# A post-norm decoder layer: input buffers lent to two late units, an earlier place for the maxima, two scratch copies, and clears moved to GpSimd

## The diff under test

- The input split of A1 is written to `x1t16[:, 1]` and that of B7 to `xt16`, both free at that time; no unit is late any more, and all code for late units goes.
- Each DRAM scratch has two copies, used in turn. A spill waits for the stacks of two units back instead of one.
- SyncE's order in a slot: spills and first stacks of unit s+2 come first, then the second stacks of the next unit where two of a kind follow each other, then the maxima of unit s+1, then what is left. For A1 and A2 ScalarE issues the key blocks and the maxima.
- The turning of the rows of A1 to A7 moves from the second quarter of a slot (t = 1) to the last (t = 3).
- The clear of `k_block["A"]` and three clears of B's operands move from VectorE to GpSimd; two clears for A go behind the first projections. GpSimd clears as 32-bit words, and clears B's operands after its first slots.
- The output bias is projected at the end of slot 0; the split of the experts' weights and the load of `wo` come one slot later, the load of the experts' weights two.

```diff
+BY_SCALAR = (1, 2)
+def turn_at(u):
+    needed_now = u[0] == "B" or unit(SLOT[u] + 3) == ("B", u[1])
+    return 1 if needed_now else 3
...
+        def in16(a, n):
+            if (a, n) == ("A", 1):
+                return x1t16[:, 1]
+            if (a, n) == ("B", NG - 1):
+                return xt16[:]
+            return (xt16 if a == "A" else ct16)[:]
...
-        scratch = {p + a: nc.dram_tensor("scratch_" + p + a, [3, P, G], F16).ap() for p in "qk" for a in "AB"}
+        scratch = {p + a: [nc.dram_tensor(f"scratch_{p}{a}{k}", [3, P, G], F16).ap() for k in range(2)]
+                   for p in "qk" for a in "AB"}
...
             def free_scratch(a, n):
-                if n > 0:
-                    sp.wait_ge(scores_stacked[a], STACK[a] * n)
-                    sp.wait_ge(t_stacked[a], STACK[a] * n)
+                if n > 1:
+                    sp.wait_ge(scores_stacked[a], STACK[a] * (n - 1))
+                    sp.wait_ge(t_stacked[a], STACK[a] * (n - 1))
...
                 if after:
                     load_input(*after)
+                if w:
+                    a, n = w
+                    free_scratch(a, n)
+                    if a == "A":
+                        spill(a, n, "q")
+                        spill(a, n, "k")
+                        if n == 0:
+                            sp.wait_ge(zeroed[a], ZERO_FILLS[a])
+                        stack_for_scores(a, n, "q")
+                        if n not in BY_SCALAR:
+                            stack_for_scores(a, n, "k")
+                    else:
+                        spill(a, n, "k")
+                        if n == 0:
+                            sp.wait_ge(zeroed[a], ZERO_FILLS[a])
+                            sp.wait_ge(cleared, CLEARED)
+                        stack_for_scores(a, n, "k")
+                        spill(a, n, "q")
                 if u and v and u[0] == v[0]:
                     stack_for_t(*v, "q")
                     stack_for_t(*v, "k")
-                if late(s + 2) and v:
+                if v and not (v[0] == "A" and v[1] in BY_SCALAR):
                     maxima(*v)
-                if w:
-                    a, n = w
-                    first, second = ("q", "k") if a == "A" else ("k", "q")
-                    free_scratch(a, n)
-                    spill(a, n, first)
-                    if n == 0:
-                        sp.wait_ge(zeroed[a], ZERO_FILLS[a])
-                    stack_for_scores(a, n, first)
-                    spill(a, n, second)
-                    stack_for_scores(a, n, second)
-                    if not (v and v[0] == a):
-                        stack_for_t(a, n, first)
-                        stack_for_t(a, n, second)
-                if v and not late(s + 2):
-                    maxima(*v)
+                if w and a == "B":
+                    stack_for_scores(a, n, "q")
+                if w and not (v and v[0] == a):
+                    stack_for_t(a, n, "q")
+                    stack_for_t(a, n, "k")
...
+            def send_key_blocks(a, n):
+                act.wait_ge(scores_written[a], 8 * n)
+                act.wait_ge(spilled["k" + a], 32 * n + 32)
+                src = scratch["k" + a][n % 2].rearrange("s (d r g) t -> r (s d) g t", r=HEADS_IN[a], d=DH)
+                for r in range(HEADS_IN[a]):
+                    rows = slice(FIRST[a] + r, FIRST[a] + 3 * DH * HEADS_IN[a], HEADS_IN[a])
+                    act.dma_start(k_block[a][rows, r], src[r]).then_inc(scores_stacked[a], 16)
+
+            def send_maxima(a, n):
+                act.wait_ge(max_t_ready[a], n + 1)
+                act.wait_ge(t_written[a], 8 * n)
+                row = q_block[a][MAX_ROW[a]:MAX_ROW[a] + 1].rearrange("p r g t -> p (r g) t")
+                act.dma_start(row, neg_max_t[a][:]).then_inc(max_stacked[a], 16)
...
-                if late(s + 2):
-                    input_lo(*w)
-                elif after and not late(s + 3):
+                if after:
                     input_lo(*after)
...
+            def clear(buf, done):
+                pool.memset(buf.bitcast(U32), 0).then_inc(done, 1)
+
+            clear(k_block["A"][:], zeroed["A"])
             pool.memset(v_block["A"][:], 0.0).then_inc(zeroed["A"], 1)
-            pool.memset(q_block["A"][:], 0.0).then_inc(zeroed["A"], 1)
+            clear(q_block["A"][:], zeroed["A"])
...
+            slot(-2)
+            clear(q_block["B"][:], cleared)
+            slot(-1)
+            pool.wait_ge(in_split["A"], 3)
+            clear(k_block["B"][S:P], cleared)
...
+                if v and v[0] == "A" and v[1] in BY_SCALAR:
+                    send_maxima("A", v[1])
+                if w and w[0] == "A" and w[1] in BY_SCALAR:
+                    send_key_blocks("A", w[1])
...
-            dve.memset(k_block["A"][:], 0.0).then_inc(zeroed["A"], 1)
-            dve.memset(q_rows["A"][96:128], 0.0).then_inc(zeroed["A"], 1)
-            dve.memset(k_rows["A"][96:128], 1.0).then_inc(zeroed["A"], 1)
             dve.wait_ge(w_hi_ready, 1)
             weight_lo(raw_b[:, W_QA:W_QB], W_QA, W_QB)
             dve.wait_ge(in_hi["A"], 1)
             dve.tensor_tensor(xt16[:, 1, :], xt[:], xt16[:, 0, :], ALU.subtract).then_inc(in_split["A"], 1)
             slot(-2)
+            dve.memset(q_rows["A"][96:128], 0.0).then_inc(zeroed["A"], 1)
+            dve.memset(k_rows["A"][96:128], 1.0).then_inc(zeroed["A"], 1)
             dve.wait_ge(first_in, 32)
             dve.tensor_copy(ident16[:], ident[:]).then_inc(ident_ready, 1)
-            dve.memset(k_block["B"][S:P], 0.0).then_inc(zeroed["B"], 1)
-            dve.memset(q_rows["B"][96:128], 0.0).then_inc(zeroed["B"], 1)
-            dve.memset(k_rows["B"][96:128], 1.0).then_inc(zeroed["B"], 1)
```

More of the change, by code:

```diff
@@ L11 @@
 F16 = mybir.dt.float16
+U32 = mybir.dt.uint32
 AX_X = mybir.AxisListType.X
@@ L47 @@
 STACK = {"A": 16 + 16 * 4, "B": 16 + 16 * 2}
-ZERO_FILLS = {"A": 5, "B": 8}
+ZERO_FILLS = {"A": 5, "B": 4}
+CLEARED = 5
+BY_SCALAR = (1, 2)
+def turn_at(u):
+    needed_now = u[0] == "B" or unit(SLOT[u] + 3) == ("B", u[1])
+    return 1 if needed_now else 3
 LEAD = 3
@@ L74, in values_at @@
     return i - 1 if same else i - 2
[L77 to L82, removed]
 def experts_at(s):
@@ L245, in spill @@
                 step, low = (1, 2) if part == "q" else (2, 1)
-                slots = scratch[part + a].rearrange("s p t -> p s t")
+                slots = scratch[part + a][n % 2].rearrange("s p t -> p s t")
                 sp.wait_ge(hi_ready[a], count)
@@ L251, in spill, with stack_rows, stack_blocks @@
                 sp.dma_start(slots[:, low], split[part + a][:, 1]).then_inc(spilled[part + a], 16)
-            def stack_rows(a, part):
+            def stack_rows(a, n, part):
                 rows, done = (q_rows, scores_stacked) if part == "q" else (k_rows, t_stacked)
                 n_r, first = HEADS_IN[a], FIRST[a]
-                src = scratch[part + a].rearrange("s (e g) t -> (s e) g t", g=H // n_r)
+                src = scratch[part + a][n % 2].rearrange("s (e g) t -> (s e) g t", g=H // n_r)
                 sp.dma_start(rows[a][first:first + 3 * DH * n_r], src).then_inc(done[a], 16)
-            def stack_blocks(a, part):
+            def stack_blocks(a, n, part):
                 blocks, done = (q_block, t_stacked) if part == "q" else (k_block, scores_stacked)
                 n_r, first = HEADS_IN[a], FIRST[a]
-                src = scratch[part + a].rearrange("s (d r g) t -> r (s d) g t", r=n_r, d=DH)
+                src = scratch[part + a][n % 2].rearrange("s (d r g) t -> r (s d) g t", r=n_r, d=DH)
                 for r in range(n_r):
@@ L273, in stack_for_scores @@
                 if part == "q":
-                    stack_rows(a, "q")
+                    stack_rows(a, n, "q")
                 else:
-                    stack_blocks(a, "k")
+                    stack_blocks(a, n, "k")
             def stack_for_t(a, n, part):
@@ L283, in stack_for_t @@
                 if part == "q":
[L284 removed]
+                    stack_blocks(a, n, "q")
                 else:
[L286 removed]
+                    stack_rows(a, n, "k")
             def free_scratch(a, n):
[L289 to L291 removed]
+                if n > 1:
+                    sp.wait_ge(scores_stacked[a], STACK[a] * (n - 1))
+                    sp.wait_ge(t_stacked[a], STACK[a] * (n - 1))
             def maxima(a, n):
@@ L342, in _ @@
             slot(-2)
+            slot(-1)
             sp.dma_start(wo[:], weights[:, W_OA:NW]).then_inc(wo_in, 16)
+            slot(0)
             sp.dma_start(rw[:], router).then_inc(experts_in, 16)
@@ L346, in _ @@
             sp.dma_start(w2[:], weights[:, W_2:W_OA]).then_inc(experts_in, 16)
-            for s in range(FIRST_SLOT + 1, LAST_SLOT + 1):
+            for s in range(1, LAST_SLOT + 1):
                 slot(s)
@@ L357, in input_lo @@
                 pool.wait_ge(in_hi[a], n + 1)
-                source, dst = (xt, xt16) if a == "A" else (ct, ct16)
```

(119 more changed lines are left out.)

6 lines of the change are left out of this document (2 added, 4 removed).

## What the kernel has to compute

```python
# x, ctx: (64, 64, 128) float32; 16 heads of 8
x = layernorm(x + (softmax(q @ k.T * 8**-0.5) @ v) @ w_out)          # A: q, k, v from x
x = layernorm(x + causal_attention(rope(q(x)), rope(k(ctx)), v(ctx)) @ o_w.T + o_b)  # B
logits = x @ router_w                                                # experts
combine = top-2 of softmax(logits), zeros elsewhere
routed = sum_e combine[e] * (silu(x @ w1[e]) @ w2[e])
shared = sigmoid(x @ gate_w) * ((silu(x @ gate) * (x @ up)) @ down)
x = layernorm(x + routed + shared)
```

## Where the time went without the edit

| | us |
|---|---|
| time, median of 3 runs | 502.02 (501.85 to 506.1) |
| the profiled execution | 503.48 |
| its span in the profile | 501.7 |
| TensorE matmuls busy | 388.8 (78%) |
| VectorE busy | 334.3 (67%) |
| ScalarE busy | 224.6 (45%) |
| GpSimd busy | 164.3 (33%) |

### Its profile

The page is one execution under the profiler, slowest core; times in us unless marked ns, Lnnn a source line. Parts: engine busy times, 40 slices in busy tenths (PEclk is TensorE's granted clock), DMA queues, the critical chain, the costliest instruction groups (busy, mean ns, idle before and its releaser), DMA issues.

```text
span 501.7 us, 18151 instructions
## 1 busy us (share of the span) xinstructions
PE 388.8 (78%) x7780; PEld 291.3 (58%) x7780; DVE 334.3 (67%) x938; ACT 224.6 (45%) x400; POOL 164.3 (33%) x163
## 2 busy tenths in 40 slices
PE   2353639609873999999979998899989848989692
PEld 0123425506652777676758676767667537777472
DVE  6794445405551786888677867686887546858974
ACT  2201424404441656555555556556546434653430
POOL 9600052230542053235322533252443242202213
PEclk9999868868995999999998999899999988999997
DMA  5484231583247406741655165326341242100001
GB/s 154 141 254 125 67 122 49 154 174 121 65 129 169 139 16 151 176 144 34 143 156 142 34 143 153 108 68 142 96 119 39 51 106 55 36 5 2 22 1 42
DMA packets 26592, 50.75 MB, mean 101 GB/s; under 512 B 3984, under 2 KB 17040, under 8 KB 24976
## 3 DMA queue, kind: packets, MB, share of 16 engines
q1 hardware_dynamic: 26512, 49.59, 37.7%
HBM read 34.63 MB, written 14.68 MB: 98 GB/s over the span
## 4 chain that ended last, share of the span: by engine, by line
PE 58%; DVE 15%; issue 12%; DMA 6%; POOL 5%; ACT 2%; SPq 2%; POOLq 0%; DVEq 0%; ACTq 0%
PE bank L515 12%; PE bank L619 9%; PE bank L558 6%; PE bank L451 5%; PE bank L567 5%; PE bank L587 5%; PE bank L453 4%; PE bank L452 4%; DVE moe L1047 3%; DVE stats L958 2%; SPq L266 2%; PE bank L506 2%; DMA scratch_qA<-split_qA 2%; DMA scratch_kA<-split_kA 1%; PE bank L577 1%
## 5 line engine op out<-in xcount | busy, mean ns | idle before, releaser
L769 ACT ACTIVATE probs<-bank 128x512 f32<-128x512 f32 x128 | 69.5, 596 | 90.1 <-PE bank L515 88.8
L1047 DVE SCALAR_TENSOR_TENSOR moe<-bank,gate,moe 128x128 f32<-128x128 f32 x256 | 71.8, 343 | 14.0 <-PE bank L619 13.2
L619 PEld LDWEIGHTS bank<-w,act_h 128*128 128x128 f32 x576 | 72.2, 191 | 12.0 <-ACT act_h L788 5.5
L619 PE MATMUL bank<-w,act_h 128*128 128x128 f32 x576 | 75.7, 279 | 3.4 <-ACT act_h L788 3.2
L788 ACT ACTIVATE act_h<-bank 128x512 f32<-128x512 f32 x72 | 41.6, 592 | 67.9 <-PE bank L453 67.4
L935 DVE TENSOR_REDUCE neg_maxB<-bank 128x8 f16<-128x512 f32 x64 | 41.3, 689 | 44.0 <-PE bank L515 44.0
L567 PE MATMUL bank<-probs,den_ones 128*32 128x64 f32 x2048 | 56.0, 226 | 3.1 <-issue 3.1
L935 DVE TENSOR_REDUCE neg_maxA<-bank 128x8 f16<-128x512 f32 x64 | 41.0, 687 | 24.6 <-PE bank L515 24.5
L515 PE MATMUL bank<-q_blockA,k_rowsA 128*64 128x256 f16 x256 | 22.8, 304 | 35.1 <-issue 25.5
L567 PEld LDWEIGHTS bank<-probs,den_ones 128*32 128x32 f32 x2048 | 41.2, 115 | 3.9 <-issue 3.7
L515 PEld LDWEIGHTS bank<-q_blockA,k_rowsA 128*64 128x64 f16 x256 | 13.6, 120 | 46.8 <-issue 44.6
(11 more groups left out here) (161 smaller groups left out, 804.7 us busy)
## 6 DMA issues: line engine op xcount, KB each, us to landing
q_rowsA<-scratch_qA SPq DMA_DIRECT2D x8, 384.0 KB
k_blockA<-scratch_kA SPq DMA_DIRECT2D x32, 96.0 KB
q_blockA<-scratch_qA SPq DMA_DIRECT2D x32, 96.0 KB
k_rowsA<-scratch_kA SPq DMA_DIRECT2D x8, 384.0 KB
k_blockB<-scratch_kB SPq DMA_DIRECT2D x16, 192.0 KB
q_rowsB<-scratch_qB SPq DMA_DIRECT2D x8, 384.0 KB
k_rowsB<-scratch_kB SPq DMA_DIRECT2D x8, 384.0 KB
q_blockB<-scratch_qB SPq DMA_DIRECT2D x16, 192.0 KB
```

Of the source, the lines that this page charges most:

```text
L619: mm = pe.matmul(to[:, t * P:(t + 1) * P], source[:, t * P:(t + 1) * P], w2[:, e, :], start=True, stop=True)
L769: act.activation(probs[:, t % 2, half * 512:half * 512 + 512], place["t", a, n, t, half][:, :], ACT.Exp, scale=SCALE).then_inc(probs_ready ...
L1047: ins = dve.scalar_tensor_tensor(out=moe[:, n % 2, t, :], in0=place["expert", n, e][:, t * P:(t + 1) * P], scalar=gate[:, n % 2, t, column ...
```

## On the chip

| | before | after |
|---|---|---|
| time, median of 4 runs | 504.06 us (501.85 to 507.06) | 455.46 us (453.63 to 458.93) |
| span of the profiled execution | 501.7 us | 456.3 us |

What follows compares the result with a forecast made beforehand. TensorE was taken to bound the full pipeline, with the change acting mainly before 160 us. Gains of 30 us, less 6 us for transfers and under 2 us for turning, gave net about 23 us: 479 us, range 465 to 496.

Steps and rivals of the forecast that it cites:

- Clears 2 us and maxima 7 us, up to the first second scores: Start: moving three VectorE clears from ahead of the first projection gains 2 us; sending the first unit's maxima early, 7 us.
- 8 us at 67 to 75 us, where the input of B0 stood behind the layer norm: At 67 to 75 us: splitting the first B unit's input ahead of the layer norm on GpSimd gains 8 us.
- 10 of the 12.51 us at 99.33: TensorE's stall after the third unit's late projection and maxima behind the next stacks: borrowed buffers and new order take 10 us.
- 3 of the 8.96 us at 149.74: TensorE's stall of 8.96 us at 149.74: 3 us of it counted as gained.
- 6 us given back because the DMA engines are busy: Stall from 100 to 112 us has DMA engines 85% busy; packing the same transfers closer gives back 6 us.
- Nothing in the full pipeline, and little for the last B unit: Change acts mainly before 160 us; the last B unit no longer late is worth little beside its query stack wait.
- Later turning, under 2 us: Turning rows at the last quarter can hold the side bank some 0.7 us in seven slots: under 2 us net loss.
- The way to a slower kernel: Transfers bound the start, leaving 6 us gain; later turning and SyncE's order cost 1 us in some twelve steady slots: 508 us.

## Looking back

### Why the prediction was wrong

Forecast were 479 us and a net gain of 23 us; 455.46 us were measured, a gain of 49 us by the medians and of 45.4 us of the span in the traces. The direction was right, the size half of what came. Of the 22 us missing in the traces, 9 lie in the start up to B1 (33.1 won, 24 forecast) and 13 behind it (12.3 won, a loss of about 1 forecast).

**The main cause.** The gain comes mainly from the order in SyncE's queue of transfers. In the kernel before, a unit's row maxima, 16 KB for which TensorE waits, stood behind the next unit's spills and stacks, and these behind the second stacks of the unit before, each with its waits: A2's maxima were ready at 90.90 us and issued at 103.83, A3's at 144.16 and 150.47. With the lent input buffers alone (the split input of A1, the second A unit, and of B7, the last unit, put into other, free buffers, so that no unit is late) the kernel took 495.6 us, 8.6 less than before; with the maxima also issued by ScalarE 480.7 (15 less again); with the lent buffers, two scratch copies and SyncE's new order 459.3 (36 less than with the lent buffers). Two copies in the old order gave 492.9 us and the same ratio as one. How much of the new order could be had with one copy is not measured.

- **Clears 2 us and maxima 7 us, up to the first second scores.** The sum held, 9.05 us, the parts less so. Putting the clears back ahead of the first projection moved this point by 1.4 us; the maxima, issued from another queue in the kernel with lent buffers, by 5.3 us; and loading 1.7 MB of weights ahead of the second unit's transfers, a part of the change that the prediction left unpriced, by 3.1 us. The wait for the maxima did not simply go: in the kernel after TensorE waits 7.82 us at that place for the projection of A2, whose input was split late.
- **8 us at 67 to 75 us, where the input of B0 stood behind the layer norm.** From A0's to A1's second scores the whole change won 12.0 us, but the lent buffers, which take B0's input out of that place, won only 4.1: a stall of 10.02 us appeared ahead of A1's second scores, since their maxima, ready at 58.61 us, were issued at 72.42 us behind A2's transfers. The step failed by reading the chain as if what lay beside it were not nearly as long. With the maxima also issued by ScalarE the same stretch took 23.4 us, 9.5 less than before.
- **10 of the 12.51 us at 99.33.** 9.65 us came from A1 to A2, so the size held. The cause named first, the late projection, was not it: with the lent buffers alone the stall was 12.64 us. Nor was it the place of the maxima by itself: with ScalarE issuing them, A1 to A2 won only 2.7 us more, and A2's own spills and first stacks, behind A1's second stacks in SyncE's queue, then set the time; the new order brought the rest.
- **3 of the 8.96 us at 149.74.** This term was mis-sized: B0 to A3 shrank by 8.8 us. The trace of before could have told: the 16 KB of maxima were issued behind 1,152 KB that A3's second scores did not need, and with ScalarE issuing them the same stretch went from 27.5 to 19.7 us.
- **6 us given back because the DMA engines are busy.** The size held: A2 to B0 grew by 2.3 and A3 to B1 by 4.1 us, 6.4 together. From 75 to 87 us the DMA engines are 100% busy at 184 GB/s while TensorE works 6.28 of 12 us, and the chain runs through the landing of B0's query rows (10.31 us, where B7's took 4.39 before) and later of B1's (4.85 us). That these landings make up all of the 6.4 us is not shown. So the start won 33.1 us where 24 were forecast.
- **Nothing in the full pipeline, and little for the last B unit.** This step failed most. B1 to A7 won 6.7 and A7 to B7 8.3 us. In the full pipeline it was again the maxima: with the lent buffers alone B1 to A7 took 170.6 us, with the maxima also issued by ScalarE 165.8, as in the new order (165.7). At the end, the landing of B7's query rows, 4.39 us on the chain of before, was taken as a price that stays. It stood there because B7 was late: its key halves were ready only at 399.58 us, and their spill went out 0.1 us later. The lent buffers had them ready 18.5 us sooner, and yet A7 to B7 took 79.4 instead of 81.1 us, as that spill and B6's maxima, ready at 389.24 and issued at 401.80 us, now stood in SyncE's queue. With the copies and the new order the stretch took 72.5. The end needed both parts.
- **Later turning, under 2 us.** Six units turn later, A1 to A6, where seven were counted. No cost is seen: B1 to A7 takes 165.7 us with the old place (lent buffers, copies and order) and 166.2 after. The way to a slower kernel did not come about: against 172.9 us before, the new order cost nothing in the steady slots.

The Trainium skill, DMA: Bandwidth & Descriptors, "Issuing engines are not separate DMA queues", states that transfers of all issuing engines run on the same 16 DMA engines and that a second issuer saves only the issuing time. No run here shows the sharing by itself: ScalarE's maxima landed in 2.1 to 3.8 us where SyncE's had taken 2.1 to 8.1, but they were also sent before the next unit's stacks and not behind them. The saving is larger than the sentence says: issuing the maxima from ScalarE saved 15 us where each issue takes 0.5 to 0.6 us. What it saved were the waits of other transfers that stood ahead of them in SyncE's program.

### What to carry to other kernels

When one engine issues all transfers in program order, read its timeline beside each stall: a small transfer that ends a wait and was issued behind large ones of a later stage can be worth the whole stall (8.8 us where one of 8.96 stood), or little where the next item of the same queue takes its place (2.7 us where one of 12.64 stood). Compare for each when it was ready and when it was issued. Order the queue by when each transfer's input is ready, and check whether a second scratch copy is what makes that order free of a circular wait. Removing one late step alone may only reveal the next item in the same queue (8.6 us of 49 here), so price a queue's order over all stages, the full and the draining ones too.

### What the runs showed of the hardware

Clearing the same buffer on GpSimd took half the time as 32-bit words. GpSimd's timeline of the kernel after:

```profile
6.34 3.51 POOL L437 MEMSET q_blockA<- 128x4096 uint32 x1
```

against 6.93 us for 128x8192 16-bit elements before. The Trainium skill, VectorE: DVE Perf Modes, "Zero memsets can be issued as uint32 (trn2)", tells this of VectorE, where a memset takes one cycle per element whatever the type. The trace of before agrees that the type does not matter there (4096 elements per partition took VectorE 3.47 us as 32-bit and as 16-bit words), and these runs show the same halving on GpSimd.

GpSimd's subtraction for A2's input, 1.15 us elsewhere, took 3.32 us in the kernel after, while VectorE copied masks at the same time (GpSimd's timeline, then VectorE's):

```profile
15.78 1.15 POOL L383 TENSOR_TENSOR x1t<-xt,x1t 128x512 f16<-128x512 f32 x1 [5.63 <-ACT x1t L762]
...
31.82 3.32 POOL L383 TENSOR_TENSOR xt<-xt 128x512 f16<-128x512 f32 x1 [11.44 <-ACT xt L762]
```
```profile
31.84 2.28 DVE L1165 COPY q_blockB<-masks 64x8192 f16<-64x8192 f16 x1
```

It ends 1.0 us after that copy. In six of the eight kernels traced here this subtraction met one of the mask copies, and it took 2.4 to 3.3 us each time; in the other two, the kernel before and the one with the weights loaded early, it met none and took its usual time. The copy can suffer too: one of 64x4096 took 2.17 instead of 1.21 us beside the subtraction with the lent buffers alone. What the two contend for was not tested.
